# Store waits moved to their readers, the last stage's first pair prepared early, and a new order of the first operations

## The diff under test

Three things are done.

1. The waits for a stage's stores leave the end of their block. Those for `x1_d`, `h1_d` and `h1T_d` stand in stage two before the loads of the last pair; those for `acc_d` in stage three, on SP before the first loads of `acc_d` and on POOL between its first two loads of butterfly weights; those for `ys_d` on POOL at the top of stage five, ahead of the gathers; those for `x3_d` on SP in stage six before the load of the fifth pair. Buffers that these stores still read (`x1`, `h1`, `hr`, `zeros`) are kept through stage two.
2. Stage six's first pair is made ready inside stage five: loaded at step 4, statistics at step 6, reciprocal deviation on POOL at step 8, normalised in place at step 10, transposed by PE in step 15 (`NP - 1`), split by ACT in step 15 and by DVE in step 16. Stage six skips all of it for its first pair, and the gelu table is loaded at the end of ACT's queue in stage five.
3. At the start, DVE takes the first statistics before the memset of `self_` and before the wait for the constants, ACT runs one exponential on one element before its first wait, and POOL's first key copy waits for the first normalised rows and is followed directly by the first `query_rest`.

```diff
@@ stage one, sync @@
-                    for j in range(2):
-                        sp.wait_ge(s_x1st[j], 16 * (NB // 2))
-                        sp.wait_ge(s_h1st[j], 16 * (NB // 2))
-                        sp.wait_ge(s_h1Tst[j], 16 * (NB // 2))
@@ stage one, gpsimd @@
                             pool.wait_ge(s_lx[t % NX], 32 * (t // NX + 1))
-                            if t >= 1:
-                                pool.wait_ge(s_xn, t + 1)
+                            pool.wait_ge(s_xn, t + 1)
...
                                             in1=one2, op=ALU.mult).then_inc(s_kv, 1)
+                            if t == 0:
+                                query_rest(0)
...
-                        query_rest(t + 3)
+                        if t + 3 > 0:
+                            query_rest(t + 3)
@@ stage one, vector and scalar @@
-                    V.memset(self_[:, :, :], 1.0).then_inc(s_kf, 1)
                     V.memset(qs[:, :, :, 3, :], 0.0).then_inc(s_c, 1)
...
+                    input_stats(0)
+                    V.memset(self_[:, :, :], 1.0).then_inc(s_kf, 1)
                     dve.wait_ge(s_c, CONSTS)
-                    input_stats(0)
...
+                    act.wait_ge(s_k0, 2)
+                    A.activation(spare[:, 2, 0:1], ident[0:1, 0:1], ACT.Exp)
                     act.wait_ge(s_c, CONSTS)
@@ stage two, sync @@
+                            if t + 4 == NP - 1:
+                                for j in range(2):
+                                    sp.wait_ge(s_h1Tst[j], 16 * (NB // 2))
+                                    sp.wait_ge(s_x1st[j], 16 * (NB // 2))
...
+                            if t + 3 == NP - 1:
+                                for j in range(2):
+                                    sp.wait_ge(s_h1st[j], 16 * (NB // 2))
                             sp.dma_start(ht[:, a, :, :], pairs(h1_d, t + 3)).then_inc(s_ht[a], 16)
-                    for j in range(2):
-                        sp.wait_ge(s_ast[j], 16 * (NP // 2))
@@ stage three, sync and gpsimd @@
                         if t == NE - 6:
+                            for j in range(2):
+                                sp.wait_ge(s_ast[j], 16 * (NP // 2))
...
-                    for j in range(2):
-                        sp.wait_ge(s_yst[j], 16 * ((NE + 1 - j) // 2))
...
                     load(0)
+                    for j in range(2):
+                        pool.wait_ge(s_ast[j], 16 * (NP // 2))
                     load(1)
@@ stage five, sync and gpsimd @@
-                        if i == NP - 2:
+                        if i == 4:
                             sp.wait_ge(s_x3st[0], 16)
                             sp.dma_start(first[:, :, :], pair(x3_d, 0)).then_inc(s_first, 16)
-                    for j in range(2):
-                        sp.wait_ge(s_x3st[j], 16 * (NP // 2))
...
+                    for j in range(2):
+                        pool.wait_ge(s_yst[j], 16 * ((NE + 1 - j) // 2))
                     for i in range(-3, NP + 1):
...
+                        if i == 8:
+                            pool.wait_ge(s_mv6, 4 + BASE_2)
...
-                    pool.wait_ge(s_mv6, 4 + BASE_2)
...
@@ stage five, vector @@
+                        if i == 6:
+                            dve.wait_ge(s_first, 48)
+                            for j in range(2):
+                                nc.vector.bn_stats(st6[:, 0, j, :], first[:, j, :]).then_inc(s_mv6, 1)
...
+                        if i == 10:
+                            dve.wait_ge(s_rs6, 2 + BASE_2)
+                            for j in range(2):
+                                TS(first[:, j, :], first[:, j, :], mv6[:, 0, j, 0:1], rs6[:, 0, j, 1:2],
+                                   ALU.subtract, ALU.mult).then_inc(s_n6, 1)
+                        if i == NP:
+                            dve.wait_ge(s_x6h, 2)
+                            for j in range(2):
+                                STT(T6s0[:, LO, :, j, :], Tc[:, :, j, :], XS, T6s0[:, HI, :, j, :], ALU.mult,
+                                    ALU.subtract).then_inc(s_e6, 1)
@@ stage five, scalar and tensor @@
+                        if i == NP - 1:
+                            act.wait_ge(s_t6, 2 + BASE_2)
+                            for j in range(2):
+                                nc.scalar.mul(T6s0[:, HI, :, j, :], Tc[:, :, j, :], XS).then_inc(s_x6h, 1)
...
+                    nc.scalar.activation(spare[:, 2, 0:1], ones[0:1, 0:1], ACT.Gelu)
...
+                        if i == NP - 1:
+                            pe.wait_ge(s_n6, 2 + BASE_1)
+                            pe.wait_ge(s_cT, NP)
+                            for j in range(2):
+                                for c in range(C):
+                                    last = nc.tensor.transpose(Tc[:, c, j, :], first[:, j, c * P:(c + 1) * P], ident[:, :])
+                                last.then_inc(s_t6, 1)
                         values(i)
@@ stage six @@
+            turns = lambda t: onp(t) and not (whole(t) and t == 0)
...
                         if onp(t + 4):
+                            if whole(t) and t == 0:
+                                for j in range(2):
+                                    sp.wait_ge(s_x3st[j], 16 * (NP // 2))
...
-                        if onp(t + 1):
+                        if turns(t + 1):
...
-                            rows = first if whole(t) and t == -1 else x6[:, a, :, :]
...
-                    nc.scalar.activation(spare[:, 2, 0:1], ones[0:1, 0:1], ACT.Gelu)
...
                     def tr(t, k):
-                        if onp(t):
+                        if turns(t):
```

More of the change, by code:

```diff
@@ L108, in build_program @@
         xq = per("xq", [P, 2, D])
+        x1 = per("x1", [P, 2, D])
+        h1 = per("h1", [P, 2, D])
+        hr = per("hr", [P, 2, 2, C, P], F16)
+        zeros = per("zeros", [P, 2, D])
         turn = [0]
@@ L1287, in build_program @@
         rs6 = per("rs6", [P, 4, 2, 2])
+        T6s0 = per("T6s0", [P, 2, C, 2, P], F16)
         s_mv6, s_rs6, BASE_2 = s_mv1, s_rs1, 2 * NB
+        s_n6, s_t6, s_e6, BASE_1 = s_xn, s_tq, s_eq, NB
+        s_x6h = s_xh3
         with ExitStack() as ph:
@@ L1386, in _ @@
                                                     op=ALU.pow).then_inc(s_rs5, 1)
-                    pool.wait_ge(s_mv6, 4 + BASE_2)
-                    nc.gpsimd.tensor_tensor(out=rs6[:, 0, :, 0:1], in0=mv6[:, 0, :, 1:2],
-                                            in1=epsc[:, :].unsqueeze(1).broadcast_to([P, 2, 1]),
-                                            op=ALU.add).then_inc(s_rs6, 1)
-                    pool.wait_ge(s_rs6, 1 + BASE_2)
-                    nc.gpsimd.tensor_tensor(out=rs6[:, 0, :, 1:2], in0=rs6[:, 0, :, 0:1],
-                                            in1=mhalf[:, :].unsqueeze(1).broadcast_to([P, 2, 1]),
-                                            op=ALU.pow).then_inc(s_rs6, 1)
+                        if i == 8:
+                            pool.wait_ge(s_mv6, 4 + BASE_2)
+                            nc.gpsimd.tensor_tensor(out=rs6[:, 0, :, 0:1], in0=mv6[:, 0, :, 1:2],
+                                                    in1=epsc[:, :].unsqueeze(1).broadcast_to([P, 2, 1]),
+                                                    op=ALU.add).then_inc(s_rs6, 1)
+                            pool.wait_ge(s_rs6, 1 + BASE_2)
+                            nc.gpsimd.tensor_tensor(out=rs6[:, 0, :, 1:2], in0=rs6[:, 0, :, 0:1],
+                                                    in1=mhalf[:, :].unsqueeze(1).broadcast_to([P, 2, 1]),
+                                                    op=ALU.pow).then_inc(s_rs6, 1)
                 @block.vector
@@ L1528, in _ @@
                                     ALU.mult, ALU.subtract).then_inc(s_we6, 1)
-                    dve.wait_ge(s_first, 48)
-                    for j in range(2):
-                        nc.vector.bn_stats(st6[:, 0, j, :], first[:, j, :]).then_inc(s_mv6, 1)
-                    for j in range(2):
-                        dve.wait_ge(s_mv6, 1 + j + BASE_2)
-                        nc.vector.bn_aggr(mv6[:, 0, j, :], st6[:, 0, j, :]).then_inc(s_mv6, 1)
+                        if i == 6:
[3 more added lines that the diff above has]
+                            for j in range(2):
+                                dve.wait_ge(s_mv6, 1 + j + BASE_2)
+                                nc.vector.bn_aggr(mv6[:, 0, j, :], st6[:, 0, j, :]).then_inc(s_mv6, 1)
+                        if i == 10:
[8 more added lines that the diff above has]
+                                    ALU.subtract).then_inc(s_e6, 1)
                 @block.scalar
@@ L1733, in build_program @@
             n6 = sb("n6", [P, 2, 2, D])
-            T6s = sb("T6s", [P, 2, 2, C, 2, P], F16)
+            T6s = [T6s0, sb("T6s1", [P, 2, C, 2, P], F16)]
             gf = sb("gf", [P, 4, 2, 2 * P])
@@ L1827, in body @@
                                 dve.wait_ge(s_t6, 2 * t + BASE_2)
```

(13 more changed lines are left out.)

4 lines of the change are left out of this document (removed).

## The program it belongs to

```
x = x + L0_xattn(layernorm(x), ctx, ctx)        # 16 heads of 16, plain attention of x to ctx
x = x + L0_ffn(layernorm(x), ...)               # 8 experts, the best 2 per row, plus a shared expert
x = x + L1_xattn(layernorm(x), ctx, ...)        # context-to-query and query-to-context attention,
                                                # then a product with W_l (4*256 wide)
x = x + L1_ffn(layernorm(x), ...)               # expand to 1024, butterfly, gelu, butterfly, contract
```

## The kernel as it stood

| | |
|---|---|
| median of 3 runs | 1080.74 us (1079.51 to 1081.39) |
| the profiled execution | 1079.54 us |
| its span, first to last instruction | 1077.6 us |
| PE busy | 992.3 us, 92% |
| DVE, ACT, POOL busy | 708.8, 558.0, 547.6 us |
| mean granted clock of PE | 0.974 |

### Profiler output for the unedited kernel

How to read it: one execution, slowest core, us unless ns; L and a number is a source line. 1 busy time by engine, 2 the same in 40 slices (tenths; PEclk the granted TensorE clock), 3 DMA queues, 4 the chain that set the end, 5 groups by cost and what they waited for, 6 DMA issues and landing times. The chain is left out here.

```text
span 1077.6 us, 27303 instructions
## 1 busy us (share of the span) xinstructions
PE 992.3 (92%) x9430; PEld 771.8 (72%) x9430; DVE 708.8 (66%) x1684; ACT 558.0 (52%) x1139; POOL 547.6 (51%) x737
## 2 busy tenths in 40 slices
PE   4999999769999799999999999949999987999998
PEld 3666666548888566666666666628999976989897
DVE  6999999757777344444444445558888854565653
ACT  5999999723555233333332222335445526766664
POOL 6777777204765489999990393246655301000000
PEclk9999999979999899999999999969999998999999
DMA  4555444346998655544211111323444211111110
GB/s 140 159 161 160 153 154 139 99 152 202 380 376 300 192 177 181 167 162 162 60 60 50 49 51 51 103 75 118 145 139 142 84 50 49 60 41 59 39 50 30
DMA packets 113818, 137.96 MB, mean 128 GB/s; under 512 B 12352, under 2 KB 102432, under 8 KB 111904
## 3 DMA queue, kind: packets, MB, share of 16 engines
q1 hardware_dynamic: 104464, 101.63, 29.9%
q0 software_dynamic: 9232, 34.67, 9.5%
HBM read 83.96 MB, written 52.30 MB: 126 GB/s over the span
## 5 line engine op out<-in xcount | busy, mean ns | idle before, releaser
L1116 ACT CAST hT<-HT 128x512 f16<-128x512 f32 x71 | 41.6, 586 | 185.5 <-PE HT L1058 185.5
L1065 PE MATMUL Ye<-wm,hT 128*128 x852 | 105.2, 273 | 1.7 <-DVE hT L1150 1.5
L1065 PE MATMUL Ge<-wm,xT 128*128 x426 | 104.8, 383 | 1.0 <-DVE xT L1154 1.0
L1065 PE MATMUL Ue<-wm,xT 128*128 x426 | 104.7, 382 | 0.0
L1065 PEld LDWEIGHTS Ye<-wm,hT 128*128 128x128 f16 x852 | 83.0, 98 | 25.9 <-issue 3.1
L936 POOL DMA_INDIRECT xs_d<-ht,slot x64 | 67.2, 1050 | 61.0 <-DVE slot L852 29.7
L1873 ACT ACTIVATE gf<-H,bup,wdesc 128x256 f32<-128x256 f32 x128 | 71.9, 564 | 50.2 <-DVE g L1842 33.8
L1901 PE MATMUL H<-T6s,wm 128*128 128x256 f16 x768 | 95.8, 276 | 1.4 <-DVE T6s L1837 1.4
L1913 PE MATMUL Y<-wm,g 128*128 128x256 f16 x768 | 93.8, 273 | 1.4 <-DVE g L1842 1.4
L1842 DVE SCALAR_TENSOR_TENSOR g<-gf,g 128x512 f16<-128x512 f32 x64 | 44.3, 692 | 69.7 <-ACT g L1878 69.7
L353 DVE TENSOR_REDUCE nmx<-S 128x8 bf16<-128x1024 f32 x64 | 78.4, 1225 | 10.0 <-PE S L532 7.1
(11 more groups left out here) (280 smaller groups left out, 2474.2 us busy)
## 6 DMA issues: line engine op xcount, KB each, us to landing
stage<-in_L_ffn_W_dram SPq DMA_DIRECT2D x24, 512.0 KB, 8.9
xs_d<-zeros SPq DMA_DIRECT2D x36, 256.0 KB, 2.6
ys_d<-ye SPq DMA_DIRECT2D x71, 128.0 KB, 1.7
xe<-xs_d SPq DMA_DIRECT2D x69, 128.0 KB, 2.2
bw<-in_L_ffn_up_weights_dram POOLq DMA_DIRECT2D x7, 1024.0 KB, 5.6
bw<-_L_ffn_down_weights_dram POOLq DMA_DIRECT2D x7, 1024.0 KB, 5.2
xb<-in_x_dram SPq DMA_DIRECT2D x32, 128.0 KB, 2.4
cb<-in_ctx_dram SPq DMA_DIRECT2D x32, 128.0 KB, 2.7
```

Source lines behind the costliest of these rows:

```text
L1065: last = nc.tensor.matmul(bank, left[:, xp, c, :], wm[:, kind, bass.ds(e, 1), wp, c * width:(c + 1) * width], start=i == 0 and c == 0, sto ...
```

## Measured

Run time went down by 0.87%.

| | before | after |
|---|---|---|
| median of six runs each | 1080.28 us (1079.51 to 1081.39) | 1070.31 us (1068.70 to 1074.84) |
| the profiled execution | 1079.54 us | 1072.16 us |
| its span | 1077.6 us | 1070.1 us |
| mean granted clock of PE | 0.974 | 0.981 |

The ratio is 0.9913, with a 95% interval of 0.9893 to 0.9933. The forecast was 1072.0 in a range of 1067.7 to 1075.5, and faster.

A forecast was written before the change was run, and what follows sets the result against it. PE fills the last stage, so the change works on PE's idle at the start and four handovers. Terms 0.7 + 0.1 + 1.8 + 0.4 + 5.7 = 8.7 us take the median from 1080.7 to 1072.0, range 1067.7 to 1075.5.

The forecast's parts named there:

- The start: First attention step: POOL's 0.98 us idle goes and PE's second turn of queries comes earlier; gain 0.7 us, ends 0.2 and 1.2.
- One to two: Handover from stage one to two: removing store waits long met saves only their passing, 0.1 us, between 0 and 0.2.
- Two to three: Handover from stage two to the experts: without SP's store wait PE starts 1.8 us earlier; ends 1.6 and 4.7.
- I let the clock fall all the same: PE's restart at the experts: half clock assumed despite the idle shortened to 1.3 us; holding would give up to 2.9 more.
- The step that failed: Experts' stage: the moved wait, on SP near the end and on POOL between two weight loads, was to cost nothing.
- Three to five: Handover from the experts to stage five: gathers save only the release's passing, 0.4 us; ends 0 and 1.3.
- Stage five: Work moved into stage five: other engines' share costs nothing beside PE's work; four transposes on PE cost 0.60 us.
- Five to six: Last handover: POOL's drain runs beside other work, release 6.0 us earlier, less 0.3 for loads behind the store; 5.7 net.
- The clock holds: Rival: PE stays at 2.4 GHz at the experts, perhaps the last stage too; 1069.1 or 1067.7 us, chance 0.28.
- The first loads decide: Rival: last stage's loads land late, clock falls there (4.0 for 5.7), half the start's gain lost; 1074.1 us, chance 0.14.
- The drain stays: Rival: POOL's drain is paid at the last release wherever its last operation stands; 3.0 us remain, 1077.7 us, chance 0.07.
- Slower: Rival: PE stays at 1.2 GHz in the last stage after stopping and restarting; 1084.6 us at 35 us more, chance 0.03.

The follow-up runs named there:

- after_again: The changed kernel run once more, unaltered, beside a later group of kernels: 1071.79 us, ratio to the kernel before 0.9927.
- fold_later: The changed kernel with the folded weights asked for at tile 45 of the experts instead of tile 43: 1067.94 us, ratio to the kernel before 0.9884.
- first_pair_alone: The kernel before with only the early preparation of stage six's first pair, all store waits at their blocks' ends: 1075.58 us, ratio 0.9958.
- drain_last: The changed kernel with POOL's queue held at the end of stage five until the last pair of x3: 1074.91 us, ratio to the kernel before 0.9947.
- start_alone: The kernel before with only the new order of the first operations: 1080.08 us, ratio 0.9995.
- waits_alone: The kernel before with only the moved store waits: 1079.84 us, ratio 0.9991.
- second_pair: The changed kernel with the last stage's second pair also loaded and normalised in stage five, its transposes left in the last stage: 1066.53 us, ratio to the kernel before 0.9876.

## Looking back

### Why the prediction was right, and where it was not

The time, the sign and the mechanism at each handover came true. That the sum came so near is in part luck: the clock, which the forecast let fall at the experts, held and gave 2.79, and a loss that it did not know, at tile 43, took 4.48. For the profiled execution the account is, from the table above, 1.10 (start, with stage one to two) + 1.78 (handover to the experts) + 2.79 (clock held there) - 4.48 (tile 43 to the end of the experts) + 1.15 (to stage five, at the first `x3_d` store) - 0.16 (transposes) + 5.37 (last handover) = 7.55 us of span.

- *The start*: right place, mis-sized: 1.05 for 0.7. The rows end at 5.53, not at 5.7 to 6.1. But "the gain passes through there" is shown only to the end of stage two: over the fourteen profiled executions the last `acc_d` store is issued at 359.3 to 360.5 with the new start and at 360.4 to 361.2 with the old, 0.8 apart in the mean. Alone it was worth 0.2 us at the end; whether it is worth more where POOL has slack stays open.
- *One to two*: 0.1 forecast; the lead changed by less than 0.1.
- *Two to three*: 1.8 forecast, 1.8 found, in the gap. "I let the clock fall all the same" held in part. With the gap of 1.3 the clock was low for 3.4 us in five of nine profiled executions and held in four; with 3.1 it was low in all five, for 6.8 us in three and 3.4 in two. The Trainium skill (TensorE: Matmul & The Clock Gate, Part 1) has idleness bring half rate back; these counts agree in direction, and show that a gap of the same length ends in a fall in one execution and not in another.
- *The step that failed*: "The wait returns on SP near the end of the experts' stage and on POOL between two weight loads [...] nothing". The moved wait cost indeed nothing. What I did not ask is what waits for POOL when PE comes earlier. In the kernel before POOL's chain ended at 565.49 and PE used it at 565.74: 0.25 us of slack, and no wait to be seen in any list of waits. A lead of 5.67 on PE met one of 2.27 on POOL; the difference and some 1.5 us for the clock were lost.
- *Three to five*: 0.4 forecast, 0.8 found at the first gather (1.99 us after the issue of its store, 2.82 before) and 1.15 at the first `x3_d` store; the other kernels with the wait moved gained 0.3 to 1.0. The end of 1.3 held.
- *Stage five*: as forecast, and the transposes cost 0.15 of their 0.60. No kernel shows a new wait.
- *Five to six*: the mechanism is right throughout: drain beside other work, SP last, up projection at once, a wait of 3.69 for some 3, statistics 3.68 after the load for 3.37. The release was mis-sized, 6.66 for 6.0, as was the tail: 1.3 given back for 0.3. Sum 5.4 for 5.7. Where the clock was low for 3.4 us instead of 6.8 (after_again, fold_later), the term was 6.6 to 6.7.
- *The rivals*: "The clock holds" came true at the experts in the profiled execution, without the time that I gave it, since tile 43 took it back. "The first loads decide" did not: the statistics came 0.3 us later against their load, and the start gained more than its forecast. "The drain stays" is refuted by first_pair_alone and drain_last together. "Slower" had no sign.

Open: the three parts alone gained 0.2, 0.5 and 4.7 us, 5.5 together, the whole 8.3 to 10.0. One reason is seen in the traces: start_alone and waits_alone each pay for a wait at tile 43 and a fall of the clock behind it, which the whole pays once. Whether that is all was not tried; the intervals are some 2 us wide.

### What to carry to other kernels

Before crediting an earlier start, look for every place where the fast engine uses a slow engine's work, and compare the two times there, wait or no wait: work that arrives just in time shows in no list of waits and takes any further lead. A gain that dies alone (here the start) may only be hidden by such a meeting point, so it should be tried again after the bound has moved, with enough runs to see it; here five against five did not settle it. And where an early start only leads into a later stop, prepare the next piece as well: half of a pair made ready earlier gave the clock away again.

### What the runs showed of the hardware

POOL's closing drain took 6.03 us directly behind an operation of 0.69 to 0.74, and 5.28 where POOL had only waited (drain_last, and stage two); the difference is about that operation, so the drain itself is some 5.3 us in this kernel's two stages with 64 gathers or scatters, even 39 us after the last of them was issued (drain_last). POOL's drains in the other stages of the kernel before (durations in ns, start):

```profile
L189 POOLq DRAIN  x1: 658/658/658, 217.7 to 217.7; - x1
...
L1004 POOLq DRAIN  x1: 2772/2772/2772, 695.3 to 695.3; - x1
...
L1752 POOLq DRAIN  x1: 807/807/807, 1043.4 to 1043.4; - x1
```

Each stands directly behind an operation, and ends 0.08 us after it in stages one and six, where POOL issued no DMA, and 2.12 after it in the experts' stage, where it issued 25 plain loads, the last of them 194 us earlier. With 5.28 after 64 this is about 0.08 us for each DMA that POOL had issued in the stage: an estimate from these three counts, which no run varied. SP, which also issues DMAs in stage five, drains in 0.12 us there (the row at 883.1 above).

A short wait of PE does not decide the clock by its length. Of the five waits at tile 43 under 1 us (0.22 in second_pair, 0.39 in after_again, 0.44 in start_alone, 0.51 in first_pair_alone, 0.73 in drain_last) only that of 0.44 stood ahead of a fall; both long ones did (2.71 in waits_alone, 3.20). And executions of one kernel differ in the clock: of after_again's six, three took 1069.2 us at a mean of 0.980 to 0.982, three 1074.3 to 1074.7 at 0.978 to 0.979. By the means the slower three spent some 6 us more at the lower level (an estimate from the two levels), which is worth about 3 of the 5 us; the rest is not explained.
